# Attention with keys on partitions for two query tiles at once, on one core

**Profile.** One profiled execution on the slowest core, in us unless ns is written; L12 is line 12 of the kernel. 1 busy time (PEld: TensorE's weight loads), 2 busy tenths in 40 slices (PEclk: granted clock), 3 DMA queues, 4 the chain that ended last, 5 costly groups with the idle time before them and its releaser, 6 DMA issues.

```text
span 281.3 us, 6413 instructions
## 1 busy us (share of the span) xinstructions
PE 275.7 (98%) x2061; PEld 269.9 (96%) x2061; DVE 185.9 (66%) x667; ACT 134.9 (48%) x304; POOL 51.9 (18%) x120
## 2 busy tenths in 40 slices
PE   6999999999999999999999999999999999999995
PEld 6998999999999999999999999999999999999994
DVE  0788587494584864946748558476475677777774
ACT  1666286344434534445335343453347565555540
POOL 1021076110101101101011010110050242222221
PEclk9999999999999999999999999999999999999999
DMA  7980000000000000000000000000000000000012
GB/s 197 370 265 3 0 2 1 2 1 3 0 0 2 0 0 0 0 0 0 0 0 0 0 0 0 0 1 0 0 0 2 0 3 37 37 37 37 37 38 77
DMA packets 7215, 8.14 MB, mean 29 GB/s; under 512 B 3670, under 2 KB 5536, under 8 KB 6944
## 3 DMA queue, kind: packets, MB, share of 16 engines
q1 hardware_dynamic: 6656, 7.95, 8.4%
q10 hardware_dynamic: 544, 0.00, 0.1%
HBM read 5.85 MB, written 2.10 MB: 28 GB/s over the span
## 4 chain that ended last, share of the span: by engine, by line
PE 97%; DMA 2%; issue 0%; DVE 0%; ACT 0%; SPq 0%
PE A L434 13%; PE A L436 13%; PE A L435 13%; PE S L434 12%; PE S L436 12%; PE S L435 12%; PE T L558 8%; PE T L703 2%; DMA ctx_nat<-in_ctx 2%; PE S L448 1%; PE B L682 1%; PE B L519 1%; PE T L464 1%; PE T L436 1%; PE T L435 1%; PE T L434 1%
## 5 line engine op out<-in xcount | busy, mean ns | idle before, releaser
L866 ACT ACTIVATE pT_hi<-T 128x512 fp32r<-128x512 f32 x64 | 33.1, 517 | 78.6 <-PE T L558 78.6
L434 PE MATMUL A<-VO_hi,pT_hi 128*128 128x256 f32 (+1 forms) x208 | 59.9, 288 | 0.0
L435 PE MATMUL A<-VO_lo,pT_hi 128*128 128x256 f32 (+1 forms) x208 | 58.5, 281 | 0.0
L436 PE MATMUL A<-VO_hi,pT_lo 128*128 128x256 f32 (+1 forms) x208 | 58.5, 281 | 0.0
L434 PE MATMUL S<-KQ_hi,xnT_hi 128*128 128x402 f32 (+1 forms) x128 | 47.9, 374 | 0.0
L436 PE MATMUL S<-KQ_hi,xnT_lo 128*128 128x402 f32 (+1 forms) x128 | 44.1, 345 | 0.0
L435 PE MATMUL S<-KQ_lo,xnT_hi 128*128 128x402 f32 (+1 forms) x128 | 44.0, 344 | 0.0
L1090 DVE TENSOR_TENSOR pT_lo<-T,pT_hi 128x512 fp32r<-128x512 f32 x64 | 37.2, 581 | 6.0 <-ACT pT_hi L866 5.0
L1074 DVE CUSTOM_DVE_ANT_0 probs<-S,key_bias 128x402 f32<-128x402 f32 x64 | 36.5, 570 | 4.2 <-PE S L436 3.0
L435 PEld LDWEIGHTS A<-VO_lo,pT_hi 128*128 128x128 f32 (+1 forms) x208 | 39.3, 189 | 0.0
L436 PEld LDWEIGHTS A<-VO_hi,pT_lo 128*128 128x128 f32 (+1 forms) x208 | 39.2, 189 | 0.0
(11 more groups left out here) (187 smaller groups left out, 597.0 us busy)
## 6 DMA issues: line engine op xcount, KB each, us to landing
X<-in_x SPq DMA_DIRECT2D x2, 1024.0 KB, 9.1
out<-X SPq DMA_DIRECT2D x7, 256.0 KB, 2.0
ctx_nat<-in_ctx SPq DMA_DIRECT2D x2, 512.0 KB, 5.9
ctx_nat<-in_ctx SPq DMA_DIRECT2D x2, 256.0 KB, 3.9
w<-in_L_ffn_W SPq DMA_DIRECT2D x1, 512.0 KB, 11.8
w<-in_L_ffn_W SPq DMA_DIRECT2D x2, 256.0 KB, 10.7
wk<-in_L_xattn_Wk SPq DMA_DIRECT2D x1, 256.0 KB, 4.8
wq<-in_L_xattn_Wq SPq DMA_DIRECT2D x1, 256.0 KB, 5.1
```

Of the source, the lines that this page charges most:

```text
L434: pe.matmul(dst, lhs_hi, rhs_hi, start=first, stop=False)
L435: pe.matmul(dst, lhs_hi, rhs_lo, start=False, stop=False)
L436: return pe.matmul(dst, lhs_lo, rhs_hi, start=False, stop=last)
L866: act.activation(dst, src, ACT.Copy).then_inc(s_pT_hi, 1)
```

**Old kernel.**

| what | before |
|---|---|
| time, median of 3 (lowest to highest) | 282.68 us (282.5 to 283.01) |
| span of the profiled execution | 281.3 us |
| TensorE busy | 275.7 us (98%) |
| VectorE busy | 185.9 us (66%) |
| ScalarE busy | 134.9 us (48%) |
| GpSimd busy | 51.9 us (18%) |
| TensorE's share of the chain that ended last | 97% |
| granted TensorE clock, in tenths of full speed | 9 or more in all 40 slices |

**Computes.**

```python
def _L0_xattn_ref(x, content_embeddings, Wq, bq, Wk, bk, Wv, bv, Wo, bo):
    queries = x @ Wq.T + bq
    keys = content_embeddings @ Wk.T + bk
    values = content_embeddings @ Wv.T + bv
    scale = 1.0 / jnp.sqrt(jnp.asarray(C, x.dtype))          # C = 256
    scores = jnp.einsum('bqc,bkc->bqk', queries, keys) * scale
    attn = jax.nn.softmax(scores, axis=-1)
    attended = jnp.einsum('bqk,bkc->bqc', attn, values)
    out = x + attended
    return out @ Wo.T + bo

def _L0_ffn_ref(x, Wg, bg, W1, W2):                          # 8 experts of 64 units, the best 2 used
    logits = xf @ Wg.T + bg
    top_gates, top_idx = jax.lax.top_k(logits, K)
    top_gates = jax.nn.softmax(top_gates, axis=-1)
    h = jax.nn.gelu(jnp.einsum('nd,erd->enr', xf, W1), approximate=False)
    eout = SCALING * jnp.einsum('enr,edr->ned', h, W2)
    ...

x = x + jnp.tanh(g_xattn[0]) * _L0_xattn_ref(_layernorm(x), ctx_1024, ...)   # x: 1 x 2048 x 256
x = x + jnp.tanh(g_ffn[0]) * _L0_ffn_ref(_layernorm(x), ...)                 # ctx_1024: 1 x 1601 x 256
```

**Modification.** The work of attention goes by groups of two query tiles (256 queries), eight groups. `scores` puts keys on partitions: for each of 13 key tiles the matmul has `KQ` as weights and 256 queries as columns, and two key tiles make one piece of 512 columns in a bank (the first piece is the short key tile of 65 keys alone). ScalarE copies each key tile's scores to SBUF with the key bias, which is now a column (`keep_scores`). VectorE keeps an elementwise running maximum over the pieces; the maximum over partitions is then found with a TensorE transpose, a reduction and a second transpose, which spreads it to all partitions. VectorE subtracts it (`less_max`), ScalarE takes the exponential and makes the high part from SBUF, VectorE the low part from SBUF. The probabilities have keys on partitions already, so `turn` is gone. The row sum comes from a column of ones in `VO_hi` (258 columns in place of 256). The transposes of the feed-forward weights are put in groups 1 to 5, the bias transposes of the keys are gone, W1 and W2 share tiles with other weights and load later, the residual is added in place, and the hardware loops are written out.

```diff
--- before.py
+++ after.py
...
@@ -100,6 +104,7 @@
         bqwk_row = sb("bqwk_row", [P, D])
         bqwk_used = sb("bqwk_used", [P, 2, D])
         kb_col = sb("kb_col", [P, KT])
+        key_bias = sb("key_bias", [P, KT])
         vo_bias = sb("vo_bias", [P, D])
         gates = sb("gates", [P, 2])
...
-            def turn(t, par, g, first=False):
-
-                if g < 2:
-                    pe.wait_ge(s_exp, t * 2 + (g + 1))
-                if first and g < 2:
-                    pe.wait_ge(s_vo_sum, KT - 2 + g)
-                if not (first and g < 2):
-                    pe.wait_ge(s_pT_lo, t * 4 + (g - 1))
-                for n in GROUPS[g]:
-                    k, at = key_rows(n), (n % 4) * P
...
-                pe.wait_ge(s_xnT_hi, t + 1)
-                pe.wait_ge(s_xnT_lo, t + 1)
-                if isinstance(t, int) and t == 1:
-                    pe.wait_ge(s_w1T_lo, 2)
-                    pe.wait_ge(s_w2T_lo, 2)
-                for c, (k0, kn) in enumerate(CHUNKS):
-                    if first:
-                        pe.wait_ge(s_kb, c + 1)
+                pe.matmul(A[0][:, 0:D], bv_wide[:, cc, :], woT[:, cc, :], start=(cc == 0), stop=False)
+            pe.matmul(A[0][:, 0:D], ones_row[:], bo_row[:], start=False, stop=True).then_inc(s_vb_mm, 1)
+
+            def bank_of_slot(s):
+
+                if s >= 4:
+                    pe.wait_ge(*last_read[s - 4])
+                return S[s % 4]
+
+            def scores(g):
+
+                pe.wait_ge(s_xnT_hi, g + 1)
+                pe.wait_ge(s_xnT_lo, g + 1)
+                for i, tiles in enumerate(PIECES):
+                    bank = bank_of_slot(slot(g, i))
+                    for j, n in enumerate(tiles):
+                        k = key_rows(n)
+                        for dc in range(DC):
+                            mm = three(bank[0:k, j * Q:(j + 1) * Q], KQ_hi[:, dc, n * P:n * P + k],
+                                       KQ_lo[:, dc, n * P:n * P + k], xnT_hi[:, dc, :], xnT_lo[:, dc, :],
+                                       dc == 0, dc == DC - 1)
+                    mm.then_inc(s_score, 1)
+
...
+                if g >= 1:
+                    pe.wait_ge(s_shift, NP * g)
+                for h in range(2):
+                    mm = pe.transpose(B[:, h * P:(h + 1) * P], max_part[:, h * P:(h + 1) * P], ident[:])
+                mm.then_inc(s_mT, 1)
+
+            def spread_max(g):
+
+                pe.wait_ge(s_mcol, g + 1)
+                for h in range(2):
+                    mm = pe.transpose(B[:, Q + h * P:Q + (h + 1) * P], max_col[:, h:h + 1].to_broadcast([P, P]),
+                                      ident[:])
+                mm.then_inc(s_mB, 1)
+
+            def weigh(g, i):
+
...
-                        pe.wait_ge(s_biased, t * 4 + (c - 3))
-                    for dc in range(DC):
-                        mm = three(S[c][:, 0:kn], xnT_hi[:, par, dc, :], xnT_lo[:, par, dc, :],
-                                   KQ_hi[:, dc, k0:k0 + kn], KQ_lo[:, dc, k0:k0 + kn], dc == 0, dc == DC - 1)
-                    mm.then_inc(s_score, 1)
-                    if not first:
...
-                for n in GROUPS[g]:
+                        pe.wait_ge(s_x1, 2 * g)
+                for n in PIECES[i]:
                     k = key_rows(n)
...
+                    for h in range(2):
+                        mm = three(A[h][:, 0:DV], pT_hi[0:k, n, h * P:(h + 1) * P], pT_lo[0:k, n, h * P:(h + 1) * P],
+                                   VO_hi[0:k, n, :], VO_lo[0:k, n, :], i == 0, n == FULL - 1)
+                mm.then_inc(s_weighed, 1)
...
+            for g in range(1, GROUPS):
+                scores(g)
+                project(g)
+                if g <= W_PIECES:
+                    transpose_weights(g - 1)
+                for i in range(NP):
+                    weigh(g - 1, i)
+                    if i == 0:
+                        transpose_max(g)
+                    elif i == 1:
+                        spread_max(g)
+                    elif i == 3 and g + 1 < GROUPS:
+                        transpose_xn(g + 1)
+                    elif i in (3, 4) and g + 1 == GROUPS:
+                        transpose_z(i - 3)
...
-            def exponentials(t, par, h):
-                if h == 0:
-                    act.wait_ge(s_ebias, t + 1)
-                    if not isinstance(t, int) or t >= 2:
-                        act.wait_ge(s_sum, t - 1)
-                cut = slice(0, HALF) if h == 0 else slice(HALF, KEYS)
-                act.activation(probs[:, par, cut], probs[:, par, cut], ACT.Exp, bias=exp_bias[:, par:par + 1],
-                               scale=SCALE, accum_out=half_sum[:, par, h:h + 1]).then_inc(s_exp, 1)
-
-            def pT_high(t, g):
-                act.wait_ge(s_pT, t * 4 + (g + 1))
-                rows, dst, src = pT_part(pT_hi, g)
-                act.activation(dst, src, ACT.Copy).then_inc(s_pT_hi, 1)
...
+            def keep_scores(g, i):
+
+                if g == 0 and i == 0:
+                    act.wait_ge(s_kb, 1)
+                if g >= 2:
+                    act.wait_ge(s_pT_lo, NP * (g - 2) + i + 1)
+                act.wait_ge(s_score, NP * g + i + 1)
+                for j, n in enumerate(PIECES[i]):
+                    k = key_rows(n)
+                    act.activation(sT[g % 2][0:k, n, :], S[slot(g, i) % 4][0:k, j * Q:(j + 1) * Q], ACT.Identity,
+                                   bias=key_bias[0:k, n:n + 1]).then_inc(s_copy, 1)
+
+            def exponentials(g, i):
+
+                act.wait_ge(s_shift, NP * g + i + 1)
+                part = piece_part(sT[g % 2], i)
+                act.activation(part, part, ACT.Exp, scale=SCALE).then_inc(s_exp, 1)
+
+            def pT_high(g, i):
+
+                act.wait_ge(s_exp, NP * g + i + 1)
+                if g >= 1:
+                    act.wait_ge(s_weighed, NP * (g - 1) + i + 1)
...
-            def biased(t, par, c):
-
-                if c == 0 and (not isinstance(t, int) or t >= 2):
-                    dve.wait_ge(s_pT, t * 4 - 4)
-                k0, kn = CHUNKS[c]
-                n = min(kn, KEYS - k0)
-                now = count(dve, t * 4 + (c + 1))
-                dve.wait_ge(s_kb, 4)
-                dve.wait_ge(s_score, now)
-                dve.tensor_tensor_reduce(
-                    out=probs[:, par, k0:k0 + n], in0=S[c][:, 0:n], in1=key_bias[:, k0:k0 + n], scale=1.0,
-                    scalar=-3.0e38, op0=ALU.add, op1=ALU.max, accum_out=chunk_max[:, par, c:c + 1]
...
-            def pT_low(t, g):
-                dve.wait_ge(s_pT_hi, t * 4 + (g + 1))
-                rows, dst, src = pT_part(pT_lo, g)
-                dve.tensor_tensor(dst, src, f32(pT_part(pT_hi, g)[1]), ALU.subtract).then_inc(s_pT_lo, 1)
-
...
+            def running_max(g, i):
+
+                two = max_two[:].rearrange("p b q -> p (b q)")
+                dve.wait_ge(s_copy, KT * g + 2 * i + 1)
+                if i == 2:
+                    dve.tensor_tensor(two, piece_part(sT[g % 2], 1), piece_part(sT[g % 2], 2), ALU.max
+                                      ).then_inc(s_max2, 1)
+                    dve.wait_ge(s_max2, g * steps + 1)
+                    dve.tensor_tensor(max_two[0:REST, 0, :], max_two[0:REST, 0, :], sT[g % 2][0:REST, FULL, :], ALU.max
+                                      ).then_inc(s_max2, 1)
+                else:
+                    dve.wait_ge(s_max2, g * steps + i - 1)
+                    dve.tensor_tensor(two, two, piece_part(sT[g % 2], i), ALU.max).then_inc(s_max2, 1)
+
+            def partition_max(g):
+
+                dve.wait_ge(s_max2, (g + 1) * steps)
+                if g >= 1:
+                    dve.wait_ge(s_mT, g)
+                dve.tensor_tensor(max_part[:], max_two[:, 0, :], max_two[:, 1, :], ALU.max).then_inc(s_fold, 1)
+
+            def query_max(g):
+
+                dve.wait_ge(s_mT, g + 1)
+                if g >= 1:
+                    dve.wait_ge(s_mB, g)
+                dve.reduce_max(max_col[:], B[:, 0:Q].rearrange("p (h k) -> p h k", h=2), AX_X).then_inc(s_mcol, 1)
+
+            def less_max(g, i):
+
+                k, n = key_rows(PIECES[i][-1]), len(PIECES[i])
+                part = sT[g % 2][0:k, PIECES[i][0]:PIECES[i][0] + n, :]
+                dve.wait_ge(s_mB, g + 1)
+                dve.tensor_tensor(part, part, B[0:k, Q:2 * Q].unsqueeze(1).to_broadcast([k, n, Q]), ALU.subtract
+                                  ).then_inc(s_shift, 1)
+
+            def pT_low(g, i):
+
+                dve.wait_ge(s_pT_hi, NP * g + i + 1)
+                dve.tensor_tensor(piece_part(pT_lo, i), piece_part(sT[g % 2], i), f32(piece_part(pT_hi, i)),
+                                  ALU.subtract).then_inc(s_pT_lo, 1)
+
+            def residual(g):
+
+                dve.wait_ge(s_gate, 1)
+                dve.wait_ge(s_proj, g + 1)
+                two = X[:, 2 * g * D:(2 * g + 2) * D]
```

(233 more changed lines are left out.)

881 lines of the change are left out of this document (345 added, 536 removed).

**After the run.** Slower: a run takes 0.9% more time than it did.

The changed kernel took 285.54 us (median of 8, 283.6 to 286.17), the kernel before 282.85 us beside it (median of 8): a ratio of 1.009, 95% interval 1.0065 to 1.0116. The change made the kernel slower by 0.9%; forecast was 272.0 us.

The account below looks back on a forecast made before the run. The prediction took TensorE, busy 98% of the span at full clock, to bound the kernel. From 282.7 us it took off 17.5 us of TensorE work and added 6.8 us of waits: 272.0 us, range 264.5 to 280.5 us.

Parts of the forecast that it names:

- the ring of engines: Maximum, spread, subtraction, exponential, low part, next maximum: nearly as long as TensorE's work; 0.4 us given back for each of seven groups.
- the other two waits: TensorE waits of about 2 us while V products are made and about 2 us where the last group meets the feed-forward stage.
- TensorE's work falls by 17 to 18 us: Attention on TensorE: net -1.0 us a query tile, 16 us in all, plus 1.4 us from the key bias transposes.
- 13 transposes of probabilities a tile gone: TensorE in attention: removing the transposes of the probabilities saves 1.4 us a query tile.
- scores a little dearer: TensorE's score products: 4.4 us a query tile before, 4.6 us after, +0.2 us.
- four transposes a group new: TensorE transposes for the maximum, four for two query tiles, adding 0.2 us a tile.
- the weighting: TensorE's weighting in attention keeps its 39 products a query tile, counted at no change.
- A product of 256 columns costs 0.118 us: TensorE: a 256-column product follows the one before after 0.118 us, used for the new scores; a 402-column one after 0.185 us.
- About 2 us while the V products are made: Time given back while the V products are made, about 2 us.
- About 2 us where the last group meets the feed-forward stage: Time given back at the passage from the last attention group to the feed-forward stage, about 2 us.
- The strongest way to the other side: VectorE-ScalarE waits stretch the ring to 23.5 us for two tiles against 22.7 before; with slower start, 290 us.
- slower by over 0.2%: Outcome for the whole kernel's time, given chance 0.10; faster by over 0.2% had 0.87, within 0.2% 0.03.

**Why the prediction was wrong.**

The change was forecast to bring the kernel from 282.7 to 272.0 us and brought it to 285.5 us. The main cause: ScalarE works its items in order, and in groups 1 to 5 of the eight (0 to 7) its queue had the normalisation of a later x ahead of the next score copies. That item waited for GpSimd's four small operations (2.46 us of idle ScalarE), so the four PSUM banks that hold scores stayed full and TensorE waited 1.4 to 1.8 us each time. Moving the normalisation behind the copies alone gave 276.7 us; leaving it and taking VectorE's statistics, on which it depends, earlier gave 276.4 us. So this one order cost some 9 us by the medians (8 us between runs of about the same clock), and without it the change would have been a gain of 2 to 3%.

The forecast missed by 13.5 us. The waits of this order are its largest part: 7.8 us where the sum had 2.8 us for the ring of engines, so 5.0 us. The granted clock, which was not in the sum, cost 3.2 us, the other two waits 2.4 us more than allowed, and TensorE's work fell by 2.0 us less than forecast. The rest is some tenths of a microsecond each, mostly in short waits.

The Trainium skill, page "PSUM — Partial Sum Buffer", says in its section "Engine vs sequencer instructions" that ScalarE, VectorE and GpSimd queues are strict first in, first out; the two orders of the same work, 285.5 us with the normalisation ahead of the copies and 276.7 us with it behind them, agree.

Point by point:

- TensorE's work falls by 17 to 18 us (13 transposes of probabilities a tile gone, scores a little dearer, four transposes a group new): nearly right, 15.5 us by the profile. The sum counted the weighting at no change; by the distances between starts it rose from 75.3 to 77.6 us, with 258 columns in place of 256 and other work between its products. Groups without a wait took 21.1 to 21.4 us where two tiles took 22.69 us before.
- A product of 256 columns costs 0.118 us with keys as weights too: right, 0.118 us.
- VectorE and ScalarE together form a ring nearly as long as TensorE's work, worth 0.4 us for each of seven groups: wrong, and this is the step that failed. It summed the durations of each engine and took the ring's length from these sums. VectorE's 17.6 us in a group did not bind: with four of the five 128x512 steps of the running maximum left out, 2.7 us a group, a group still took 23.10 us, and with all of VectorE's work in place and the normalisation moved, TensorE had no wait in groups of 21.4 us. What bound was an order: ScalarE's copies stood behind an item that waited for VectorE's late statistics and then for GpSimd (2.15 us busy in a group), which the sum left out. The waits for a bank came to 7.8 us, where the sum had 2.8 us.
- About 2 us while the V products are made: 3.1 us, 1.9 us before the scores of group 1 and 1.2 us at its maximum.
- About 2 us where the last group meets the feed-forward stage: 3.3 us, again an order. ScalarE took the high part of hidden tile 1 only after the gelu of tile 3, whose routing came late. With that order turned round, alone, the gap fell to 0.65 us and the time to 281.4 us.
- Not in the sum at all: the granted clock fell to half twice behind the two longest waits, 3.2 us.
- The strongest way to the other side, waits between VectorE and ScalarE stretching the ring to 23.5 us and 290 us, was near for a group (23.1 us), but not for the time (285.5 us). It did not name GpSimd's part or the order of ScalarE's items, and slower by over 0.2%, which is what happened, had a chance of 0.10.

With three orders mended (statistics earlier, hidden tile 1 earlier, no gap before the scores of group 1) the same change took 269.5 us, 4.7% under the kernel before. So the idea gained 13.4 us of the 17.5 us that its removed work promised, and the order in which it was first written gave all of that back. That this is below the 272.0 us forecast does not bear the forecast out: it was made for the kernel as written. What stays open: the wait of 1.3 us at the first maximum of group 1, and whether the normalisation moved as well would bring more; neither was tried.

**What to carry to other kernels.**

When work moves to helper engines, do not stop at the busy sum of each: walk the queue of the engine that frees the bottleneck's banks, item by item, and for each item ask what it waits for and what stands behind it. An item that is needed only much later and waits for a slow small chain belongs behind the items that free a bank, or its chain has to start earlier. A new gap can also cost more than its own length: here a gap of 2.0 us was followed by a stretch at half clock that took 1.7 us more, in most executions of the changed kernel.

**What the runs showed of the hardware.**

- Behind gaps of TensorE of 2.0 and 3.4 us the granted clock fell from 2.4 to 1.2 GHz, in some executions only. The changed kernel has two such gaps (2.0 and 3.4 us) and had a mean granted clock of 0.988 in six of its eight runs (285.4 to 286.2 us) and 0.994 in two (283.6 and 283.7 us). With the 3.4 us gap cut to 0.65 us it was 0.992 or 0.993 in all four runs; with that cut and the statistics earlier, so that of the long gaps only the one of 2.0 us was left, 0.994 twice, 0.999 and 1.000; with no gap over 1.3 us after the start-up 1.000 in all four. The kernel before was at 1.000 in 17 of 18 runs and at 0.994 in one. The three kernels with only the normalisation moved, only the statistics moved, or only the running maximum shortened have both long gaps, and one run at 1.000 each. In the profile of the one with the statistics moved, one of two drops lay at 7.5 us, in the start-up, so a long gap is not the only occasion. Five gaps of 1.4 to 1.8 us a kernel went without any drop at them in the profiled execution. The Trainium skill, page "TensorE: Matmul & The Clock Gate", section "Part 1: The HAM clock gate", names the same two levels, 1.2 and 2.4 GHz, and has the lower one follow idleness; the two stretches at 0.50 agree on the levels, and each came within 1.2 us of the end of a long gap.
- Small GpSimd operations took longer beside VectorE. In the changed kernel the addition on 128x2 took 0.57 us and the product behind it 0.63 us while VectorE ran a 128x512 subtraction of two SBUF inputs; with the statistics moved they met VectorE idle, or reading one of its inputs from PSUM (`T` in the VectorE line below), and took 0.22 and 0.20 us, and the chain from first start to last end 1.67 us in place of 2.46 us:

```profile
111.57 0.22 POOL L391 TENSOR_SCALAR x_ve<-x_mv 128x2 f32<-128x2 f32 x1 [19.69 <-DVE x_mv L1115]
111.87 0.71 POOL L393 TENSOR_TENSOR x_rstd<-x_ve,minus_half 128x2 f32<-128x2 f32 x1
112.67 0.23 POOL L394 TENSOR_SCALAR x_negm<-x_mv 128x2 f32<-128x2 f32 x1
113.04 0.20 POOL L397 TENSOR_TENSOR x_shift<-x_negm,x_rstd 128x2 f32<-128x2 f32 x1
```

```profile
112.68 0.69 DVE L1119 TENSOR_TENSOR xnT_lo<-T,xnT_hi 128x512 fp32r<-128x512 f32 x1 [1.21 <-ACT xnT_hi L849]
```

The Trainium skill, page "GPSIMD Engine Reference", section "1. Specifications", says that GpSimd shares its SBUF interfaces with VectorE and contends with VectorE instructions that have two SBUF inputs; these rows agree. The change put 14 such instructions into each group (seven low parts, six running maxima, one fold), and two of them lengthened the chain that ScalarE waited for by some 0.8 us. That alone was not the cause of TensorE's waits: with only the normalisation moved the same two operations still took 0.60 and 0.64 us on average, and no wait for a bank was left.
